# Softmax normalization moved from the attention result to the weights in a banded attention stage

## The edit

The sum's reciprocal is multiplied by the gain (112x16) and then into all the weights e (112x672), before they are written to DRAM; SyncE therefore waits for this multiply and no longer for the exponential. `wide`, its transposes (`spread`) and `scaled` go, with the waits that belong to them. The steps at which the parts of a chunk's rest are placed are changed in both classes: batches follow each other at 14 steps instead of 12 in `During`, and in `Ending` a batch's division is placed among the maxima and subtractions of the others, the updates stand behind everything else on DVE, and the context's normalization is one piece at step 29.

```diff
--- before.py
+++ after.py
@@ -304,7 +304,6 @@
...
         mx, den, rden = sb("mx", [T, U, H]), sb("den", [T, U, H]), sb("rden", [T, U, H])
-        wide = xn
         a, aT = sb("a", [T, 2, T * H]), sb("aT", [T, 2, H * T])
...
@@ -324,8 +323,7 @@
...
         ve_m = [Progress(core, f"vector_max{u}", ("max", 1), ("sub", 1)) for u in range(U)]
-        ve_n = [Progress(core, f"vector_norm{u}", ("den", 1), ("rden", 1), ("wide", 1)) for u in range(U)]
-        ve_s, pe_s = [Progress(core, f"vector_scaled{u}", ("scaled", 1)) for u in range(U)], one("tensor", "spread", U)
+        ve_n = [Progress(core, f"vector_norm{u}", ("den", 1), ("rden", 1), ("gain", 1), ("e", 1)) for u in range(U)]
         ve_w = [Progress(core, f"vector_x{u}", ("out", 1), ("stats", 1)) for u in range(U)]
...
@@ -336,19 +334,20 @@
...
             BACK, BIAS = {1: NG - 2, 3: NG - 1}, {8: NG - 2, 10: NG - 1}
-            MAX, SUB, EXP = ({n + 12 * u: u for u in range(U)} for n in (11, 12, 13))
-            DIVIDE = {17 + 12 * u: u for u in range(U)}
-            TURN = {25 + 12 * (n // 4) + 2 * (n % 4): n for n in range(4 * U)}
-            ATTEND, SCALED, PROJECT = ({n + 12 * u: u for u in range(U)} for n in (33, 41, 42))
-            UPDATE = {min(50 + 12 * u, NI - 1): u for u in range(U)}
+            MAX, SUB, EXP = ({n + 14 * u: u for u in range(U)} for n in (11, 12, 13))
+            DIVIDE = {15 + 14 * u: u for u in range(U)}
+            TURN = {29 + 14 * (n // 4) + 2 * (n % 4): n for n in range(4 * U)}
+            ATTEND, PROJECT = ({n + 14 * u: u for u in range(U)} for n in (37, 39))
+            UPDATE = {min(47 + 14 * u, NI - 1): u for u in range(U)}
...
             BACK, BIAS = During.BACK, During.BIAS
-            MAX, SUB, EXP = ({n + 2 * u: u for u in range(U)} for n in (11, 12, 13))
-            DIVIDE = {20 + u: u for u in range(U)}
-            TURN = {30 + 6 * (n // 4) + n % 4: n for n in range(4 * U)}
-            ATTEND, SCALED, PROJECT, UPDATE = ({n + 6 * u: u for u in range(U)} for n in (34, 35, 38, 40))
-            CONTEXT = {36: 0, 42: 1, 48: 2}
+            MAX, SUB, EXP = ({n: 0, n + 2: 1, n + 6: 2, n + 12: 3} for n in (11, 12, 13))
+            DIVIDE = {16: 0, 20: 1, 26: 2, 28: 3}
+            TURN = {30 + 4 * n // 3: n for n in range(4 * U)}
+            ATTEND, PROJECT = ({n + 6 * u: u for u in range(U)} for n in (36, 37))
+            UPDATE = {80 + u: u for u in range(U)}
+            CONTEXT = 29
...
@@ -387,7 +386,7 @@
...
                         sp.wait_ge(got[u], c * DMA)
-                    sp.wait_ge(ac_e.sem, ac_e.at(c, "exp", u))
+                    sp.wait_ge(ve_n[u].sem, ve_n[u].at(c, "e"))
                     near = bass.AP(skew.tensor, u * T * P, [[P + H, T], [1, NEAR * H]])
...
@@ -443,20 +442,17 @@
...
-            def context_normed(part):
+            def context_normed():
...
                 src = core.context
-                if part == 0:
-                    dve.wait_ge(ctx_in, 2 * DMA)
-                    run.ahead_arrived(dve)
-                    lnc.vector(dve, ve_c, 0, lambda t, q: src[:, t, :], lambda t: None)
-                    return
-                if part == 1:
-                    dve.wait_ge(po_c.sem, po_c.at(0, "lncrs"))
-                for t in range(2 * ST if part == 1 else 0):
+                dve.wait_ge(ctx_in, 2 * DMA)
+                run.ahead_arrived(dve)
+                lnc.vector(dve, ve_c, 0, lambda t, q: src[:, t, :], lambda t: None)
+                dve.wait_ge(po_c.sem, po_c.at(0, "lncrs"))
+                for t in range(2 * ST):
                     nc.vector.scalar_tensor_tensor(out=src[:, t, :], in0=src[:, t, :], scalar=lnc.mv[:, t, 0:1], in1=following.gain,
                                                    op0=ALU.subtract, op1=ALU.mult).then_inc(ve_c.step("gain", t), 1)
-                for t in range(2 * ST if part == 2 else 0):
+                for t in range(2 * ST):
                     dve.wait_ge(ve_c.sem, ve_c.at(0, "gain", t))
...
@@ -468,7 +464,6 @@
...
                         dve.wait_ge(written[u], (c - 1) * 2 * DMA)
-                        dve.wait_ge(ve_n[u].sem, ve_n[u].at(c - 2, "den"))
                 dve.wait_ge(pe_g.sem, pe_g.at(c, "turned", g))
...
@@ -490,17 +485,10 @@
...
                 dve.wait_ge(ve.sem, ve.at(c, "rden"))
-                if u == 0 and c + 2 < NCH:
-                    dve.wait_ge(pe_x.sem, pe_x.at(c + 2, "xT", KD - 1))
-                if c:
-                    dve.wait_ge(pe_s.sem, pe_s.at(c - 1, "spread", u))
-                nc.vector.tensor_tensor(wide[:, u].rearrange("p (h e) -> p h e", h=H), rden[:, u, :].unsqueeze(2).to_broadcast([T, H, HD]),
-                                        self.gain.unsqueeze(2).to_broadcast([T, H, HD]), ALU.mult).then_inc(ve.step("wide"), 1)
-
-            def scaled(c, u):
-                dve.wait_ge(pe_s.sem, pe_s.at(c, "spread", u))
-                dve.wait_ge(ac_o.sem, ac_o.at(c, "oT", u))
-                nc.vector.tensor_tensor(oT[:, u % 2], oT[:, u % 2], ps[:, 6, KD * T:2 * KD * T], ALU.mult).then_inc(ve_s[u].step("scaled"), 1)
+                nc.vector.tensor_tensor(rden[:, u, :], rden[:, u, :], self.gain, ALU.mult).then_inc(ve.step("gain"), 1)
+                dve.wait_ge(ve.sem, ve.at(c, "gain"))
+                by_dist = e[c % 2][:, u].rearrange("p (j h) -> p j h", h=H)
+                nc.vector.tensor_tensor(by_dist, by_dist, rden[:, u, :].unsqueeze(1).to_broadcast([T, J, H]), ALU.mult).then_inc(ve.step("e"), 1)
...
@@ -535,23 +523,18 @@
...
                             divide(c - 1, after.DIVIDE[i])
-                        if i in after.SCALED:
-                            scaled(c - 1, after.SCALED[i])
                         if i in after.UPDATE:
...
                     if c == NCH:
-                        if i in after.CONTEXT:
-                            if after.CONTEXT[i] == 0:
-                                for u in range(U):
-                                    dve.wait_ge(ve_w[u].sem, ve_w[u].at(0, "stats"))
-                                norm_vector(core, dve, lead, 0, U)
-                            context_normed(after.CONTEXT[i])
+                        if i == after.CONTEXT:
+                            for u in range(U):
+                                dve.wait_ge(ve_w[u].sem, ve_w[u].at(0, "stats"))
+                            norm_vector(core, dve, lead, 0, U)
+                            context_normed()
                         continue
...
                             dve.wait_ge(pe_x.sem, pe_x.at(c, "xT", KD - 1))
-                        if c >= 2:
-                            dve.wait_ge(pe_s.sem, pe_s.at(c - 2, "spread", U - 1))
                         front(c + 1)
...
@@ -689,13 +672,9 @@
...
                 if u >= 1:
-                    ten.wait_ge(ve_s[u - 1].sem, ve_s[u - 1].at(c, "scaled"))
+                    ten.wait_ge(ac_o.sem, ac_o.at(c, "oT", u - 1))
                 else:
                     bank_free(c)
-                ten.wait_ge(ve_n[u].sem, ve_n[u].at(c, "wide"))
-                for b in range(KD):
-                    ins = nc.tensor.transpose(ps[:, 6, (KD + b) * T:(KD + b + 1) * T], wide[:, u, b * 128:(b + 1) * 128], core.ident[0:T, 0:T])
-                ins.then_inc(pe_s.step("spread", u), 1)
                 for h in range(H):
...
@@ -704,7 +683,7 @@
...
             def project(c, u):
-                ten.wait_ge(ve_s[u].sem, ve_s[u].at(c, "scaled"))
+                ten.wait_ge(ac_o.sem, ac_o.at(c, "oT", u))
                 if u >= 1:
...
```

## What the kernel has to compute

```python
def _L0_attn_ref(x, w_qkv, w_out, pos_bias, scale_embed, if_gain):
    _OFFSETS = list(range(41)) + [128, 96, 384]
    ...
    k_mod = k_g * (1.0 + scale_embed)
    scores = jnp.einsum('bhtd,bhtjd->bhtj', q, k_mod) * scale
    scores = scores + pos_bias.T[None, :, None, :]
    scores = jnp.where(valid[None, None], scores, jnp.finfo(scores.dtype).min)
    attn = jax.nn.softmax(scores, axis=-1)
    out = jnp.einsum('bhtj,bhtjd->bhtd', attn, v_g)
    out = out * if_gain[None, :, None, None]
    out = out.transpose(0, 2, 1, 3).reshape(B, T, C)
    return out @ w_out
x = x + _L0_attn_ref(_layernorm(x, axis=-1), ...)
```

## Baseline

| what | value |
|---|---|
| median of 3 runs | 3532.32 us (3527.75 to 3538.65) |
| profiled execution: time / span | 3538.65 us / 3536.8 us |
| mean granted TensorE clock | 0.948 of full speed |
| PE busy, whole span | 3161.7 us (89%) |
| DVE busy, whole span | 1799.0 us (51%) |
| ACT busy, whole span | 1187.0 us (34%) |
| PE / DVE busy from 130 to 150 us | 19.30 / 16.81 of 20 us |
| PE / DVE busy from 190 to 210 us | 20.00 / 16.98 of 20 us |
| PE / DVE busy from 230 to 250 us | 17.05 / 19.86 of 20 us |
| PE / DVE busy from 290 to 300 us | 1.33 / 9.79 of 10 us |
| granted clock, 290 to 300 us | 0.50 |
| last DVE update of x in the stage | begins at 325.11 us, 0.42 us long |

### Profiler output for the unedited kernel

One profiled execution on the slowest core, in us unless ns is written; L12 is line 12 of the kernel. 1 busy time (PEld: TensorE's weight loads), 2 busy tenths in 40 slices (PEclk: granted clock), 3 DMA queues, 4 the chain that ended last, 5 costly groups with the idle time before them and its releaser, 6 DMA issues. The chain is left out here.

```text
span 3536.8 us, 75093 instructions
## 1 busy us (share of the span) xinstructions
PE 3161.7 (89%) x30356; PEld 2187.3 (62%) x30356; DVE 1799.0 (51%) x4527; ACT 1187.0 (34%) x2326; POOL 928.6 (26%) x773
## 2 busy tenths in 40 slices
PE   8997999999977887879778999779997999989989
PEld 3434555555666774657544555479997885566656
DVE  8896544543233363443486666543333763355543
ACT  1222333333223333222225555422222562244433
POOL 1002433432000000324417787611111210104001
PEclk9998999999988998989988999989999999999989
DMA  5223000001033010544601110078886300021100
GB/s 158 65 75 83 9 17 10 9 9 27 25 56 24 4 40 15 142 122 148 193 9 44 31 30 26 22 274 331 325 326 238 113 2 13 29 72 49 53 14 18
DMA packets 173983, 287.23 MB, mean 81 GB/s; under 512 B 79184, under 2 KB 144261, under 8 KB 164338
## 3 DMA queue, kind: packets, MB, share of 16 engines
q1 hardware_dynamic: 166194, 262.48, 24.0%
q0 software_dynamic: 7488, 20.46, 1.7%
HBM read 244.49 MB, written 28.48 MB: 77 GB/s over the span
## 5 line engine op out<-in xcount | busy, mean ns | idle before, releaser
L2667 PE MATMUL ps<-L_ffn_xsT,arena 128*128 128x128 f32 x2584 | 303.8, 276 | 1.1 <-DVE L_ffn_xsT L2466 0.6
L2667 PEld LDWEIGHTS ps<-L_ffn_xsT,arena 128*128 128x128 f32 x2584 | 295.8, 192 | 4.5 <-DVE L_ffn_xsT L2466 3.3
L162 POOL TENSOR_TENSOR rstd<-nsc,mhalf 112x4 f32<-112x4 f32 (+2 forms) x24 | 39.2, 1635 | 900.8 <-DVE nsc L155 899.8
L842 POOL TENSOR_TENSOR L_xattn_rn<-L_xattn_ss,mhalf 125x16 f32<-125x16 f32 (+1 forms) x64 | 185.6, 2901 | 258.6 <-DVE L_xattn_ss L905 258.6
L3348 POOL TENSOR_TENSOR L_xattn_pT<-L_xattn_pT,L_xattn_keep 125x678 int32<-125x678 int32 x128 | 190.2, 1507 | 72.1 <-ACT L_xattn_pT L3603 72.1
L2565 ACT ACTIVATE L_ffn_silu<-ps,arena 128x128 f32<-128x128 f32 x280 | 102.9, 368 | 269.4 <-PE ps L2667 253.7
L2475 DVE SCALAR_TENSOR_TENSOR L_ffn_hT<-ps,arena,L_ffn_silu 128x128 f32<-128x128 f32 x280 | 97.9, 350 | 154.9 <-ACT L_ffn_silu L2565 154.9
L1019 PE MATMUL ps<-arena,L_xattn_cT 128*125 128x512 f32 x384 | 166.1, 592 | 0.0
L723 PE MATMUL ps<-L_attn_prod,arena 128*32 128x448 f32 (+28 forms) x672 | 153.6, 492 | 11.9 <-DVE L_attn_prod L523 11.5
L2344 POOL DMA_INDIRECT L_ffn_rows_out<-L_ffn_ys,L_ffn_dest x78 | 79.6, 1020 | 320.0 <-DVE L_ffn_ys L2484 304.4
L2680 PE MATMUL ps<-arena,L_ffn_hT 128*128 128x256 f32 x646 | 153.0, 381 | 7.6 <-ACT L_ffn_ys L2574 7.4
(11 more groups left out here) (604 smaller groups left out, 6830.2 us busy)
## 6 DMA issues: line engine op xcount, KB each, us to landing
arena<-in_L_ffn_up SPq DMA_DIRECT2D x35, 2056.0 KB, 8.0
arena<-in_L_ffn_down SPq DMA_DIRECT2D x35, 1152.0 KB, 8.5
L_xattn_ctxT<-in_ctxT SPq DMA_DIRECT2D x48, 375.0 KB, 3.5
arena<-in_L_ffn_up SPq DMA_DIRECT2D x43, 384.0 KB, 4.5
L_attn_a<-L_attn_skew SPq DMA_DIRECT2D x16, 784.0 KB, 5.2
L_xattn_ctx<-in_ctx SPq DMA_DIRECT2D x30, 375.0 KB
arena<-L_xattn_kp SPq DMA_DIRECT2D x64, 93.8 KB, 3.3
L_xattn_mask<-in_mask SPq DMA_DIRECT2D x32, 164.1 KB, 8.4
```

Of the source, the lines that this page charges most:

```text
L842: nc.gpsimd.tensor_tensor(rn[0:r, i], ss[0:r, i], core.mhalf[0:r, 0:H], ALU.pow).then_inc(po_r.step("root", i), 1)
L2667: ins = nc.tensor.matmul(ps[:, 2 + b % 4, half * TS:(half + 1) * TS], self.up(i % WU, k, half * HM + m), xsT[:, i % 2, k], start=(k == 0), ...
```

## On the chip

New time over old: 1.0052, so slower.

| | before | changed |
|---|---|---|
| median of 11 runs | 3530.84 us (3525.67 to 3541.75) | 3550.14 us (3543.95 to 3570.36) |
| ratio, 95% interval | | 1.0052 [1.0041, 1.0063] |
| profiled execution: time / span | 3538.65 / 3536.8 us | 3551.58 / 3549.8 us |
| mean granted TensorE clock | 0.948 | 0.946 |

The change made the kernel 0.5% slower, some 15 to 22 us by the interval. Only the first stage's code differs. In the profiled executions that stage ends 22.4 us later (348.50 against 326.11 us), while the two times lie only 12.9 us apart, since the profiled execution of before happened to be 8 us above its median. So the stage is compared by its own marks: a chunk from the first maximum on VectorE (DVE) to the first maximum of the next, and the last chunk's rest from there to the end of its last statistics.

What follows compares the result with a forecast made beforehand. The prediction took DVE and PE as both nearly full in the overlapped chunks, with nothing to hide behind in the last. 4 us there plus 4.5 us at the end gave +8.5 us, to 3541 us, range 3524 to 3558.

Steps and rivals of the forecast that it cites:

- VectorE's work is worth most of its length there: Overlapped chunks of the first stage: DVE and PE both nearly full, so added DVE work costs most of its length.
- +0.7 us a batch: Overlapped chunks: full-size and small multiply, less the dropped widening and scaling on DVE; +8.4 us for twelve batches.
- I keep +4 us: Overlapped chunks: +8.4 us of DVE work, set against a vanishing wait, some slack and 7 us of dropped PE transposes.
- one wait that goes: Overlapped chunks: DVE's wait for the copied result, part of 9.7 us, disappears.
- The ending, +4.5 us: Last chunk's rest: later stores and a held second projection, less 1 us a batch from dropped transposes and scalings; net +4.5 us.
- The hold of 3 us: Last chunk's rest: the context's normalization, put ahead of the updates, delays the second projection about 3 us.

## Afterwards

### Why the time lay within the range and its cause was not foreseen

**The cause.** The changed kernel is 0.5% slower (3550.14 against 3530.84 us) mainly because, in the three chunks whose softmax overlaps the next chunk's loop, VectorE (DVE) asks for a batch's exponential two steps of the loop behind the step at which it stands on ScalarE (ACT), and not four as before. DVE then stands waiting, and TensorE (PE) runs out of the products that DVE makes for it. With that one step number put back (the sum and the division at step 17 for 15) and everything else as changed, the kernel took 3536.26 us, 14 us less; with that one number changed in the kernel before (15 for 17), that kernel took 3546.26 us, 0.39% [0.26, 0.51] more than before, with the same DVE work and 4.0 us more in the second chunk, while DVE's wait for the exponential in it grew from 2.4 to 5.9 us. The three overlapped chunks together (from first maximum to first maximum) show it without the noise of the later stages:

| division at | kernel before, spacing 12 | changed work, spacing 12 | changed work, spacing 14 |
|---|---|---|---|
| step 17 | 209.3 us (before) | 211.3 us | 212.9 us |
| step 15 | 219.0 us | 221.3 us | 226.9 us (the change) |

Down a column is the two steps: 9.7, 10.0 and 14.0 us. From the first to the second column is the new work, less the dropped transposes, with its own offsets of the later steps: 2.0 and 2.3 us; these were not tried apart. From the second to the third is the wider spacing of the batches (14 steps for 12): 1.6 and 5.6 us, so most of what it costs comes only together with the early division. The last chunk's rest adds 4.2 us (39.7 to 43.9).

**"VectorE's work is worth most of its length there": about half, with the division late.** With spacing and division as before and the rest as changed, DVE was busy 3.7 us more in the three chunks (193.5 against 189.8 us) and they took 2.0 us more; the dropped transposes are in that. With the division early, the gain multiplied over all the weights too made 8.6 us more work and 11.4 us more time. So what DVE's work is worth depends on the placement. And the work was little of it: in the second chunk DVE's busy time grew by 1.1 us and its waits by 5.5 us, from 5.8 to 11.3 us.

**"+0.7 us a batch" for the multiply less what it replaces: mis-sized.** The multiply was priced by the subtraction over the same 112x672 elements, 1.34 us. It took 0.86 us. The subtraction goes through the tile head by head, with 16 elements between neighbours; the multiply takes it in storage order. The new work is 0.86 + 0.18 - 0.42 - 0.38 = 0.24 us a batch, a third of what was forecast, 2.9 us and not 8.4 for the twelve overlapped batches. The Trainium skill, SBUF — State Buffer, section "Door 1: The DMA port swizzle", says that consecutive accesses within one 16-byte line run at full bandwidth and that each access to a new line pays a penalty. These rows agree with it in direction: 1.34 us where neighbours lie 64 bytes apart, 0.86 us where they adjoin. The two differ in their broadcast operand as well, so the rows don't single out the stride.

**"I keep +4 us" for the overlapped chunks: the step that failed.** They took 17.6 us more. The prediction put the longer waits at nothing: it counted durations added and removed and one wait that goes, and did not ask what each engine stands waiting for at the new steps. DVE may be at most 8 products ahead of PE, and ScalarE's exponential stands in program order behind copies that wait for PE: at batch 1, behind the copy of the last k, which waits for the matmul that PE makes at step 21. A division at DVE's step 27 or 29 therefore makes DVE wait until PE has done that matmul. In the second chunk of the kernel before this cost 2.4 us at step 29; moved to step 27 it cost 5.0 us. In the changed kernel batch 1 stands at step 29 as before, by its wider spacing, and cost 2.4 us again, but the batches 0 and 2 waited as well, 0.8 and 1.8 us, which they did not before; with the division two steps later only 0.4 us was left of all three. Behind such a wait come the sum, the reciprocal and the multiplies, in which DVE makes no products, and the matmuls of PE waited 8.2 us for products in that chunk and not 2.4.

**The clock: not the main cause.** Behind the 3.1 us in which PE was idle, the granted clock fell. For 2.7 us it was 0.59 of full speed, so most of them were spent at the lower of its two levels, 1.2 GHz and not 2.4 (the changed kernel, stretches around the stall, same columns as the first table):

```profile
177.90:180.90 3.00, 0.00 (x0) 0.00 (x0) 2.90 (x7) 0.47 (x1) 0.00 (x0) 1.00 0.06 17
180.90:183.60 2.70, 2.67 (x10) 1.01 (x12) 2.70 (x6) 0.00 (x0) 0.00 (x0) 0.59 0.31 94
```

The Trainium skill, TensorE: Matmul & The Clock Gate, section "HAM oscillation — how this bites in real kernels", describes idle gaps that leave the next burst of matmuls at the lower clock, and this stall agrees. But a lower clock is neither needed for the longer chunk nor enough for it: the kernel before with the early division lost 4.0 us in each of the first two chunks at a granted clock of 1.00, and the changed kernel with spacing and division put back took 72.9 us for the first chunk at 0.95, where before took 72.5 us at 1.00:

```profile
78.06:150.95 72.89, 68.74 (x441) 29.45 (x440) 66.93 (x128) 20.34 (x40) 0.00 (x0) 0.95 0.22 61
```

**The ending, +4.5 us: right in size (4.2 us), half right in reason.** The forecast was that the last chunk's first store of weights comes about 5 us later, as it waits for the division, and that the context's normalization, put ahead of the updates of x, holds the second projection. The store does wait for the division in the program, and PE's first transpose of the returned weights (its first turn) begins 15.5 us after the first maximum and not 12.3, 3.2 us later. The hold of 3 us was wrong: the first update began at 334.93 us, right behind the normalization, and the second projection at 336.73 us, behind its own product with v, which began only at 335.24 us. So it was that product, and not the update, that the projection waited for. With the late division in the overlapped chunks of the changed kernel the last chunk's rest still took 43.7 us, with spacing 12 as well 43.9 us, and with only the early division in the kernel before 39.4 us, so the 4.2 us come with the moved multiply and the new steps of the ending. These two were not tried apart. With spacing 12 and the early division the rest took 47.4 us on the same steps, which stays unexplained.

**The time.** 3541 us was forecast in a range of 3524 to 3558 us, and the 3550.14 us lie in it. But 8.5 us more was forecast and 19.3 us more was measured. That the time fell within the range is partly luck: a multiply priced too high made up for some of the waits that were put at nothing, and the range was wide against the change.

**The largest wait was not the cause.** The longest single wait of DVE in the changed kernel's second chunk is 4.2 us for the last projection, whose update stands two steps behind it. With spacing 12 it was 0.3 us, yet the chunk was only 1.4 us shorter, and the wait for the exponential was 6.4 us and not 5.1. With spacing 14 and the division late the wait for the projection stayed at 4.1 us, and the chunk was 5.5 us shorter. A likely reading, not shown by itself: while DVE may lead by no more than 8 products, a wait late in the chunk mostly spends a lead that the next wait would have spent.

**What stays open.** What added work costs in the early placement: with the gain also multiplied over all the weights, the three chunks had 3.0, 2.9 and 2.8 us more DVE work and were 6.1, 4.1 and 1.3 us longer, and the kernel took 3566.27 us. The trace shows longer waits of PE for products (11.0 us in the second chunk against 8.2) and granted clocks of 0.90, 0.96 and 0.98 against 0.98, 0.98 and 0.95, so the excess goes with the lower clock, but the two were not taken apart.

### What to carry to other kernels

When a diff moves steps as well as work, price each wait at its new step: for every instruction that waits for another engine, ask what stands ahead of its producer in that engine's program order, and how far the waiting engine may lead. Put a term for the waits into the sum beside the one for the work; here the work grew by 1.1 us a chunk and the waits by 5.5. Busy time plus waits makes up the stretch for any engine that works in program order, so that sum shows where its time went, and only a run with the step moved shows what a wait is worth. And do not rank waits by their length: a wait counts when taking it away does not lengthen the next one.

### What the runs showed of the hardware that was not expected

A VectorE tensor_tensor in fp32 over 112x672 elements took 0.858 us in storage order, with the second operand broadcast over the outer dimension, and 1.33 to 1.34 us with the elements taken at a stride of 16 and the second operand broadcast over the inner one. With a second such multiply in storage order, by the gain, each of the two took the same 0.858 us. Which of stride and broadcast makes the difference, the runs don't tell.
